# Two graph convolutions and an edge pass on one core: the second convolution's rows, split and first four blocks in another order

## What was changed

The second convolution's first table half is handled as follows. Its sums, scaling and bias (five VectorE operations) stand ahead of the wait for the largest count, and so ahead of the flag, beside the last block of the first convolution, which belongs to the other half. After the flag, the last operation of the first half's rows and the first half's split are interleaved with the second half's rows; ScalarE's order becomes high and middle of the first half, then high and middle of the second. TensorE starts once the first half is split: it runs 25 of the 49 matmuls of each of the first four blocks, in four banks, and when the second half is split the other 24 of each. From the fifth block on the order is that of before. The arithmetic is the same.

```diff
--- before.py
+++ after.py
@@ -239,6 +239,7 @@
         unit_ps = [pa[:, i, 0:UCOLS] for i in range(2)]
         span_ps = [pb[0:1, 0, 0:NW], pc[0:1, 0:NW]]
         sums = [pc, pd]
+        first_sums = [pc, pd, pe_iota, pf]
         mlp_out = [pc, pd]
         lin_sums = [pc[:, 0:P], pf[:, 0:P]]
         base_ps = pf[:, 0:HALVES * P]
@@ -599,12 +600,21 @@
 
             def split_parts(i):
 
-                for h, blocks in enumerate(TABLE_HALVES):
+                def high(h, blocks):
                     act.wait_ge(tm_ready, 2 * i + h + 1)
                     act.activation(table_sb[:, blocks, part_of(0)], tmsg[:, blocks, :], ACT.Copy).then_inc(hi_ready, 1)
-                for h, blocks in enumerate(TABLE_HALVES):
+
+                def middle(h, blocks):
                     act.wait_ge(rest_ready, 2 * i + h + 1)
                     act.activation(table_sb[:, blocks, part_of(1)], agg_gcn[:, blocks, part_of(0)], ACT.Copy).then_inc(mid_ready, 1)
+                if i == 0:
+                    for piece in (high, middle):
+                        for h, blocks in enumerate(TABLE_HALVES):
+                            piece(h, blocks)
+                else:
+                    for h, blocks in enumerate(TABLE_HALVES):
+                        high(h, blocks)
+                        middle(h, blocks)
             split_parts(0)
 
             def next_idx(ps, g, s):
@@ -703,16 +713,17 @@
 
                 def copies(i, last_batch=True, one_before=True):
 
-                    sums_copy(1, i * RB, sums[0])
+                    banks_of = sums * 2 if last_batch else first_sums
+                    sums_copy(1, i * RB, banks_of[0])
                     if one_before:
                         batch_out(i - 2, RB)
                     if last_batch:
                         batch_turned(lin2, 0, i - 1, RB, HID)
-                    sums_copy(1, i * RB + 1, sums[1])
-                    sums_copy(1, i * RB + 2, sums[0])
+                    sums_copy(1, i * RB + 1, banks_of[1])
+                    sums_copy(1, i * RB + 2, banks_of[2])
                     if last_batch:
                         batch_std(i - 1, RB)
-                    sums_copy(1, i * RB + 3, sums[1])
+                    sums_copy(1, i * RB + 3, banks_of[3])
                     if last_batch:
                         batch_turned(ln2, 1, i - 1, RB, P)
                 copies(0, last_batch=False, one_before=False)
@@ -894,23 +905,26 @@
             step(dve.tensor_tensor(std1[:, :], std1[:, :], dinv[:, :], ALU.mult))
             dve.sem_inc(passed, 1)
 
-            def split_rest(i):
-
-                for h, blocks in enumerate(TABLE_HALVES):
-                    dve.wait_ge(hi_ready, 2 * i + h + 1)
-                    dve.tensor_tensor(agg_gcn[:, blocks, part_of(0)], tmsg[:, blocks, :], table_sb[:, blocks, part_of(0)],
-                                      ALU.subtract).then_inc(rest_ready, 1)
-                for h, blocks in enumerate(TABLE_HALVES):
-                    dve.wait_ge(mid_ready, 2 * i + h + 1)
-                    dve.tensor_tensor(table_sb[:, blocks, part_of(2)], agg_gcn[:, blocks, part_of(0)],
-                                      table_sb[:, blocks, part_of(1)], ALU.subtract).then_inc(split_ready[i], 1)
-                dve.wait_ge(split_ready[i], 2)
+            def rest(i, h):
+                blocks = TABLE_HALVES[h]
+                dve.wait_ge(hi_ready, 2 * i + h + 1)
+                dve.tensor_tensor(agg_gcn[:, blocks, part_of(0)], tmsg[:, blocks, :], table_sb[:, blocks, part_of(0)],
+                                  ALU.subtract).then_inc(rest_ready, 1)
+
+            def lowest(i, h):
+                blocks = TABLE_HALVES[h]
+                dve.wait_ge(mid_ready, 2 * i + h + 1)
+                dve.tensor_tensor(table_sb[:, blocks, part_of(2)], agg_gcn[:, blocks, part_of(0)],
+                                  table_sb[:, blocks, part_of(1)], ALU.subtract).then_inc(split_ready[i], 1)
 
             dve.wait_ge(ln1.out, CHUNKS)
             for blocks in TABLE_HALVES:
                 tm = tmsg[:, blocks, :]
                 dve.tensor_tensor(tm, tm, bc(std1[:, blocks], HID), ALU.mult).then_inc(tm_ready, 1)
-            split_rest(0)
+            for piece in (rest, lowest):
+                for h in range(2):
+                    piece(0, h)
+            dve.wait_ge(split_ready[0], 2)
 
             pairs = dve.alloc_register("pairs_dve")
             span = [dve.alloc_register(f"span_dve{i}") for i in range(2)]
@@ -1034,6 +1048,40 @@
             dve.wait_ge(key_ready[1], NB // 2 + 1)
             dve.wait_ge(win_out, NW + 2)
             dve.tensor_reduce(most[:, :], counts[:, :], AX.X, ALU.max).then_inc(most_ready, 1)
+            def all_rows(ap, n):
+
+                return ap.rearrange("p (a c) -> p a c", a=1).to_broadcast([P, n, ap.shape[1]])
+
+            def row_views(h):
+
+                blocks = TABLE_HALVES[h]
+                a = agg_gcn[:, blocks, :]
+                return a, a[:, :, part_of(0)], tmsg[:, blocks, :], bc(dinv[:, blocks], HID), blocks.stop - blocks.start
+
+            def add_part(h, i):
+                a, total, _, _, _ = row_views(h)
+                step(dve.tensor_tensor(total, total, a[:, :, part_of(i)], ALU.add))
+
+            def add_own(h):
+                _, total, tm, _, _ = row_views(h)
+                step(dve.tensor_tensor(total, total, tm, ALU.add))
+
+            def scale_rows(h):
+                _, total, _, scale, n = row_views(h)
+                step(dve.tensor_tensor(total, total, scale, ALU.mult))
+                step(dve.tensor_tensor(total, total, all_rows(b1_all[:, :], n), ALU.add))
+
+            def rows_out(h):
+                _, total, tm, scale, _ = row_views(h)
+                dve.scalar_tensor_tensor(tm, total, 0.0, scale, ALU.max, ALU.mult).then_inc(tm_ready, 1)
+
+            def early_rows():
+                add_part(0, 1)
+                add_part(0, 2)
+                add_own(0)
+                scale_rows(0)
+            dve.wait_ge(sums_out[0], TABLE_HALVES[0].stop + 2)
+            early_rows()
             dve.wait_ge(most_row, 1)
             step(dve.tensor_reduce(over_f[:, :], pa[0:1, 0, 0:P], AX.X, ALU.max))
             dve.tensor_scalar(over_i[:, :], over_f[:, :], float(EXACT), None, ALU.is_ge).then_inc(over_ready, 1)
@@ -1047,6 +1095,8 @@
                 dve.sem_inc(passed, 1)
                 gcn_pass(gcn[0])
                 dve.wait_ge(table_stored[0], 16)
+                early_rows()
+                dve.sem_inc(passed, 1)
 
             def gcn_sum(first, n, to):
 
@@ -1059,23 +1109,18 @@
                 step(dve.tensor_tensor(s0, s0, tm, ALU.add))
                 return dve.tensor_tensor(to, s0, bc(dinv[:, blocks], HID), ALU.mult)
 
-            def all_rows(ap, n):
-
-                return ap.rearrange("p (a c) -> p a c", a=1).to_broadcast([P, n, ap.shape[1]])
-
-
-            for blocks in TABLE_HALVES:
-                n = blocks.stop - blocks.start
-                tm, a = tmsg[:, blocks, :], agg_gcn[:, blocks, :]
-                total = a[:, :, part_of(0)]
-                step(dve.tensor_tensor(total, total, a[:, :, part_of(1)], ALU.add))
-                step(dve.tensor_tensor(total, total, a[:, :, part_of(2)], ALU.add))
-                step(dve.tensor_tensor(total, total, tm, ALU.add))
-                step(dve.tensor_tensor(total, total, bc(dinv[:, blocks], HID), ALU.mult))
-                step(dve.tensor_tensor(total, total, all_rows(b1_all[:, :], n), ALU.add))
-                dve.scalar_tensor_tensor(tm, total, 0.0, bc(dinv[:, blocks], HID), ALU.max, ALU.mult).then_inc(tm_ready, 1)
-            dve.wait_ge(tm_ready, 4)
-            split_rest(1)
+
+            rows_out(0)
+            add_part(1, 1)
+            rest(1, 0)
+            add_part(1, 2)
+            lowest(1, 0)
+            add_own(1)
+            scale_rows(1)
+            rows_out(1)
+            rest(1, 1)
+            lowest(1, 1)
+            dve.wait_ge(split_ready[1], 2)
             with dve.If_ne(over, 0):
                 step(dve.memset(agg[:, :], 0.0))
                 dve.sem_inc(passed, 1)
@@ -1304,7 +1349,7 @@
 
             def convolve(i, b, block, bank, blocks=range(NB)):
 
-                if blocks[0] == 0:
+                if blocks[0] == 0 and bank is not pe_iota and bank is not pf:
                     pe.wait_ge(sums_out[i], b + 1)
                     pe.sem_inc(passed, 1)
                 by_source = block.rearrange("p (d h) -> p h d", h=NB)
@@ -1441,22 +1486,28 @@
                 with pe.Fori(0, BATCHES) as k:
                     batch_steps(k, RB)
             with pe.Else():
+                early, late = [range(half.start, half.stop) for half in TABLE_HALVES]
+                pe.wait_ge(split_ready[1], 1)
+                for j in range(RB):
+                    pe.wait_ge(adj_loaded[j], 16)
+                    convolve(1, j, adj[j], first_sums[j], early)
                 pe.wait_ge(split_ready[1], 2)
-
```

(12 more changed lines are left out.)

## The program it belongs to

```python
def gcn_conv(x, edge_index, W, b):
    h = x @ W
    deg = segment_sum(1, dst);  dinv = rsqrt(deg)
    msg = h[src] * (dinv[src] * dinv[dst])[:, None]
    return segment_sum(msg, dst) + b

h = relu(layernorm(x))
x = x + gcn_conv(relu(gcn_conv(h, W1, b1)), W2, b2)       # 128 -> 64 -> 128
h = relu(layernorm(x))
w = silu(edge_attr @ We1 + be1) @ We2 + be2
agg = segment_sum(w * (h[src] @ Wlin), dst)
x = x + h + silu(agg @ Wn1 + bn1) @ Wn2 + bn2
```

## Baseline

| | before |
|---|---|
| median of three runs | 3495.11 us (3494.26 to 3499.10) |
| the profiled execution | 3496.07 us, its span 3494.4 us |
| granted clock, mean | 0.877 |
| TensorE busy | 2937.5 us (84%) |
| VectorE busy | 2056.2 us (59%) |
| ScalarE busy | 959.5 us (27%) |
| GpSimd busy | 1497.0 us (43%) |
| chain that ended last | GpSimd 41%, TensorE 34%, issue 17%, VectorE 5% |

### Its profile

One profiled execution on the slowest core, in us unless ns is written; L12 is line 12 of the kernel. 1 busy time (PEld: TensorE's weight loads), 2 busy tenths in 40 slices (PEclk: granted clock), 3 DMA queues, 4 the chain that ended last, 5 costly groups with the idle time before them and its releaser, 6 DMA issues.

```text
span 3494.4 us, 70143 instructions
## 1 busy us (share of the span) xinstructions
PE 2937.5 (84%) x19624; PEld 2134.7 (61%) x19625; DVE 2056.2 (59%) x4694; ACT 959.5 (27%) x2055; POOL 1497.0 (43%) x1601
## 2 busy tenths in 40 slices
PE   5979999999999879977777878788778777887877
PEld 4742456777677679955555556556555555555555
DVE  7999999999998844443443344334434443443343
ACT  5110224455566511122212112222122222222212
POOL 0000000000000000067777777777777777777774
PEclk8989999999999989978888887887887888888788
DMA  2000011222223379733333333333333333333332
GB/s 62 0 0 0 38 56 75 84 92 104 112 112 130 138 289 347 285 75 78 79 78 80 80 77 80 80 76 79 79 80 77 80 80 80 79 77 79 77 77 69
DMA packets 278856, 324.79 MB, mean 93 GB/s; under 512 B 231023, under 2 KB 238344, under 8 KB 266142
## 3 DMA queue, kind: packets, MB, share of 16 engines
q1 hardware_dynamic: 227518, 217.13, 18.7%
q0 software_dynamic: 51168, 106.07, 11.5%
HBM read 238.00 MB, written 85.09 MB: 92 GB/s over the span
## 4 chain that ended last, share of the span: by engine, by line
POOL 41%; PE 34%; issue 17%; DVE 5%; DVEq 1%; ACT 1%; POOLq 1%; DMA 0%; ACTq 0%; SPq 0%
POOL shared L504 41%; PE pb L1318 8%; PE pa L1318 8%; PE pc L1312 6%; PE pd L1312 5%; PE pd L1276 3%; PE pf L1278 1%; DVE shared L960 1%; PE pb L1419 1%; DVE loop L960 1%; ACT shared L642 1%; DVEq L960 0%; PE pa L1412 0%; PE pb L1546 0%; PE pb L1286 0%
## 5 line engine op out<-in xcount | busy, mean ns | idle before, releaser
L504 POOL DMA_INDIRECT shared<-lin_table,idx x1568 | 1482.1, 945 | 479.1 <-issue 477.6
L1139 DVE TENSOR_TENSOR shared<-pb,shared 128x512 f32<-128x512 f32 x392 | 252.5, 686 | 1174.2 <-DMA shared<-lin_table,idx 1174.2
L533 POOL DMA_DIRECT2D lin_table<-c x12 | 9.3, 771 | 1476.1 <-issue 1286.5
L1493 PE MATMUL pb<-we_sb,shared 128*128 128x128 f32 x3136 | 629.5, 363 | 0.0
L1493 PEld LDWEIGHTS pb<-we_sb,shared 128*128 128x128 f32 x3136 | 535.0, 258 | 122.8 <-issue 122.5
L736 ACT ACTIVATE shared<-pa,be_col 128x512 f32<-128x512 f32 x392 | 248.2, 684 | 1110.6 <-PE pa L1482 1110.6
L1489 PE MATMUL pb<-be_parts,ones 3*128 3x512 bf16 x392 | 181.5, 463 | 400.4 <-DVE shared L1139 400.2
L960 DVE TENSOR_SCALAR shared<-col_h,shared 128x784 bf16<-128x784 f16 x1027 | 383.0, 416 | 5.4 <-issue 4.3
L1489 PEld LDWEIGHTS pb<-be_parts,ones 3*128 3x128 bf16 x392 | 36.6, 93 | 465.0 <-issue 449.6
L1482 PE MATMUL pa<-shared,we_sb 64*128 64x512 f32 x784 | 298.0, 847 | 0.7 <-ACT shared L731 0.7
L1318 PE MATMUL pb<-shared,c 128*128 128x392 bf16 x1376 | 278.8, 331 | 1.9 <-DVE shared L960 0.7
(11 more groups left out here) (233 smaller groups left out, 3731.4 us busy)
## 6 DMA issues: line engine op xcount, KB each, us to landing
adjacency<-shared SPq DMA_DIRECT2D x49, 1568.0 KB, 5.6
shared<-adjacency SPq DMA_DIRECT2D x49, 1568.0 KB, 8.7
shared<-in_edge_attr_dram SPq DMA_DIRECT2D x195, 256.0 KB, 3.1
shared<-lin_table,idx POOLq DMA_INDIRECT x1568
lin_table<-c POOLq DMA_DIRECT2D x12, 256.0 KB, 7.1
out_dram<-xr SPq DMA_DIRECT2D x12, 256.0 KB
shared<-in_dst_dram SPq DMA_DIRECT2D x1, 512.0 KB
shared<-in_src_dram SPq DMA_DIRECT2D x1, 512.0 KB
```

The costliest lines, as they stand in the source:

```text
L504: pool.indirect_dma_start(out=dest(s, j), out_offset=None, in_=table, in_offset=bass.IndirectOffsetOnAxis(ap=idx[:, s, j:j + 1], axis=0)). ...
L1139: dve.tensor_tensor(msgs[s % 2][:, h, :, :], pb[:, h, :].rearrange("p (i f) -> p i f", f=F), rows[:, h, :, :], ALU.mult).then_inc(msg_read ...
L1493: last = pe.matmul(pb[:, h, i * F:(i + 1) * F], act_t[:, h, i * P:(i + 1) * P], we2_sb[:, :], start=False, stop=(i == 3))
```

## Measured

About level: a run takes 0.20% less time than it did.

The changed kernel takes 3489.8 us (median of 13 runs, 3488.3 to 3494.0) against 3496.96 us before in the same comparison; the ratio is 0.9980 (0.9972 to 0.9988). It is faster by 7.2 us, not by the 10.6 us between 3495.1 and the forecast 3484.5. On another chip, beside other kernels, the same two gave 3487.4 and 3494.3 us, ratio 0.9981 (0.9972 to 0.9990).

A forecast was written before the change was run, and what follows sets the result against it. The prediction took TensorE's 30.0 us idle time, held by VectorE and ScalarE, as the bound: four blocks done at 1251.1 (1242.8 plus 8.3) instead of 1262.2, 11 us off, 3484 us. It predicted 3484.5 us, range 3481 to 3489.5.

The forecast's parts named there:

- The time at which the first four blocks are done moves the end one for one: Second convolution: TensorE was taken as busy without a gap from there to the edge pass, after standing idle 30.0 us.
- 100 of the first 196 matmuls run under the split, at the low clock at first, in 11 to 16 us, done at 1240 to 1245: Second convolution's first four blocks: these matmuls, with most of the slow first block (7.1 us against 4.1), fill TensorE's wait.
- The early operations begin at 1209.4 and end near 1218.7, the flag comes 5.5 us later, and the split is complete hardly earlier than before: VectorE ahead of the flag: five operations of about 1.86 us, 9.3 us together, begin in its 3.86 us idle time.
- The first half is split near 1229 and the second near 1242.8: Table split on VectorE and ScalarE: times by the earlier durations, the second half hardly earlier than the 1243.1 of before.
- 96 matmuls of 0.085 us remain, 8.3 us: TensorE after the whole split at 1242.8: the rest of four blocks, done at 1251.1 instead of 1262.2.
- The loads of the fifth block on may cost 1 to 2 us: Loads of blocks 5 to 8: buffers come free only from 1245, TensorE wants the first at 1251; 1 to 2 us lost.
- the sum of 11 us: Whole kernel: time taken off by having four blocks done at 1251.1 instead of 1262.2, giving 3484 us.
- the term of the split: Before the late matmuls: the forecast time for splitting the table, first half near 1229 and second near 1242.8.

## Looking back

### Why the kernel became faster, and by less than forecast

The measured gain of 7.2 us (3496.96 to 3489.8, ratio 0.9980, 0.9972 to 0.9988) comes from 100 matmuls of the second convolution's first four blocks, which TensorE runs while VectorE and ScalarE still split the second half of the table. Of the 30.0 us that TensorE idled before the second convolution about 10.7 us are filled (1231.2 to 1241.8). From the start of the first convolution's last block to the start of the second convolution's fifth block it is 45.8 us instead of 53.4, and everything behind it moves by that.

The forecast, 3484.5 us with a range from 3481 to 3489.5, had the direction and the source of the gain right; the time lies 0.3 us above the range, and the gain is two thirds of the one forecast. The 0.3 us say little by themselves: the kernel before came out at 3496.96 us in this comparison and at 3495.11 us in the one the forecast started from. What counts is the missing gain, 3.0 to 3.5 us of the stretch. Step by step:

- *The time at which the first four blocks are done moves the end one for one.* Right. From the fifth block to the first gather it is 235.9 us in both kernels.
- *100 of the first 196 matmuls run under the split, at the low clock at first, in 11 to 16 us, done at 1240 to 1245.* Right in the main: they took 10.7 us and were done at 1241.8.
- *The early operations begin at 1209.4 and end near 1218.7, the flag comes 5.5 us later, and the split is complete hardly earlier than before.* The first parts are right (1209.6, 1218.8). With only this new order and TensorE waiting as before, the split was complete 1.3 us later than before the change, and the kernel took 3495.3 us against 3494.6, no difference.
- *The first half is split near 1229 and the second near 1242.8.* Failed: they were split at 1231.0 and 1244.7. The sum took every VectorE operation to follow the one ahead of it, and asked of the loads only whether they are there in time, which they were. Ahead of the last operation of the first half's split VectorE stood 2.2 us (2.6 in a second profile) with no semaphore to wait for. An instruction packet moved in that time among matrix loads that used the DMA engines fully. With the loads held back until the first half was split, the packet moved 2.8 us earlier, counted from the branch on the flag, and the gap was 0. With the loads in two pairs and the flag 5 us earlier the gap was 0.36 us, the fifth block started 2 us earlier and the kernel took 3484.1 us, against 3487.4 for the changed kernel beside it; the stretch up to the fifth block accounts for 1.9 of these 3.3 us, and the rest is not explained (the edge pass, with the same code, took 1993.9 and 1996.3 us in the two profiles). The late flag alone isn't the reason: with the early rows put behind the flag, and so the flag early, the gap was still 1.99 us, as the four loads together last 17 us. The Trainium skill ("Runtime: NRT & Kernel Launch", Instruction fetch mechanics) says that each sequencer fetches its next instructions through a DMA queue of its own, and that a taken branch can leave it waiting. The trace agrees on the fetch by DMA, with the packet; VectorE passes the branch on the flag 7 us before the gap, and whether the branch or only the place in the program calls for this packet, no run separates. The page's remark that such fetches are mostly hidden did not hold beside 426 GB/s of loads.
- *96 matmuls of 0.085 us remain, 8.3 us.* Sized wrongly in one profile of two. In the first TensorE stood idle for 2.9 us, and the granted clock fell 1.0 us after it had resumed (mean 0.66 over the first late half); the 96 matmuls took 9.8 us. In the second the gap was 2.4 us, the clock stayed at 1.00 and they took 8.1 us. With the gap filled by 32 matmuls on zeros the clock stayed at 1.00 in the one profile taken, which leaves open how much the filling does.
- *The loads of the fifth block on may cost 1 to 2 us.* Named, but left out of the sum of 11 us. It is the next floor. The fifth block needs the first block's buffer, which comes free with the first late half, and it started 6.6 to 7.3 us after the end of that half in all eight profiles with halves. In the first profile of the changed kernel this load landed 6.6 us after its issue at 1248.15, so about 0.2 us ahead of the start at 1254.91; the profile names the last ScalarE copy as the releaser there, and the DMA in the other seven. The three other late halves fill only about 6.2 us of it. So the fifth block starts about 2.2 + 6.9 = 9.1 us after the split and not 8.3 us, whatever the clock does in the later halves. Where the table was cut 28 to 21, beside the loads in pairs, and the late matmuls took 1 us less than with the same loads and the even cut, the wait for this load grew from 0.83 to 1.68 us and almost nothing was won.

Added up from the start of the last block: forecast 34.0 us to the split and 8.3 us behind it, 42.3 us. Measured 35.6 + 10.2 = 45.8 us in the first profile (10.2 being 3.2 for the first late half at the low clock and 7.0 for the load) and 36.0 + 9.3 = 45.3 us in the second. So 1.6 to 2.0 us of the 3.0 to 3.5 us missing are the late split, 0.8 to 1.0 us the load, and 1.1 us, in one of the two, the clock. The main step that failed is the term of the split. That the loads cause the gap is shown by its coming and going with their time. That it is a fetch, and the packet seen VectorE's own, is inferred, as the profile does not name the packet's engine; the inference rests on seven profiles in which VectorE resumed 1.8 to 2.0 us behind the packet. In the kernel before no instruction packet moved in this stretch, so its durations could not show the term.

With the fetch's loss taken away (two operations ahead of the flag, loads in two pairs) and 28 filling matmuls, the kernel took 3482.9 us against 3494.3 us before, ratio 0.9967 (0.9955 to 0.9979), and the stretch was 43.0 us instead of 53.4: the gain of the forecast is to be had, but not in the order of the change. How much of it the filling gives isn't settled; without it the kernel took 3484.1 us, and the intervals overlap.

### What to carry to other kernels

When an engine's program is put in another order beside a burst of loads, ask where its instruction fetches will fall: here one fell into the burst that the flag releases, and a gap with no releaser ("issue") with an instruction packet in it was the sign. Spreading the burst, with the flag out earlier, took 1.9 to 2.4 us off the stretch up to the fifth block (45.3 and 45.8 us to 43.4), nearly as much as the early work itself (48.5 to 45.8 us). When the work behind a wait is cut short, take the next term from the buffer that it frees and the time of a load, not from the matmuls, and compare such small steps by a stretch between two landmarks, since one execution's total varied by more than they are worth.

### What the runs showed of the hardware

- An instruction fetch, as far as the packet's time tells, can stand behind data: VectorE idled 1.8 to 2.6 us in five profiles with four loads at once, not at all with no load in flight, and 0.25 and 0.36 us where the first pair of loads had just ended. It resumed 1.8 to 2.0 us behind the packet in each. The same signs stand beside an idle queue too: in the kernel before, VectorE idled 3.17 us at a DMA share of 0.03 behind its split (1243.02 to 1246.19, an instruction packet at 1244.05), where nothing needed it.
- TensorE's clock fell from 2.4 to 1.2 GHz 1.0 us after TensorE had resumed from an idle time of 2.9 us, and 0.5 us after one of 2.00 us (loads held back); it did not fall behind idle times of 2.3 and 2.4 us. In these short idle times the grant was 1.00. So the length of the idle time doesn't decide it in these runs, and one profile does not tell which state a kernel is in.
- A load of 1568 KB, issued on free DMA engines, let its matmuls start 6.6 to 7.3 us after its buffer was released (the next load, issued 2.0 to 2.6 us behind it in two profiles of the changed kernel, moves beside it), though a row of such loads moves at 426 GB/s, 3.8 us for each.
- The edge pass took 1993.3 to 1997.0 us, with the same code. Nothing in these runs explains the 3.7 us.
